# Tap products turned in half-width pieces and dealt in thirds between sampling taps, in a fused deformable and quantised convolution kernel

**Trace summary.** How to read it: one execution, slowest core, us unless ns; L and a number is a source line. 1 busy time by engine, 2 the same in 40 slices (tenths; PEclk the granted TensorE clock), 3 DMA queues, 4 the chain that set the end, 5 groups by cost and what they waited for, 6 DMA issues and landing times.

```text
span 101.0 us, 1884 instructions
## 1 busy us (share of the span) xinstructions
PE 84.4 (84%) x750; PEld 61.2 (61%) x750; DVE 65.0 (64%) x178; ACT 54.8 (54%) x96; POOL 5.0 (5%) x10
## 2 busy tenths in 40 slices
PE   5989998994699999999998899999846959698400
PEld 2344664562699999999987799556322438284100
DVE  1135389999599926950004953498689795857970
ACT  5003564999979219929997002540547154453770
POOL 7401100000000000000000120000000000000000
PEclk9999999999669999999999999999999999999985
DMA  2999400000000000000000000000000000000056
GB/s 24 316 342 313 184 0 0 0 6 0 0 0 0 6 0 0 6 6 0 0 0 0 6 0 0 0 0 6 0 0 0 0 0 0 0 6 3 0 187 229
DMA packets 3273, 4.15 MB, mean 41 GB/s; under 512 B 256, under 2 KB 2688, under 8 KB 3264
## 3 DMA queue, kind: packets, MB, share of 16 engines
q1 hardware_dynamic: 2992, 3.76, 11.5%
q10 hardware_dynamic: 272, 0.26, 0.7%
HBM read 2.98 MB, written 1.05 MB: 40 GB/s over the span
## 4 chain that ended last, share of the span: by engine, by line
PE 52%; ACT 23%; DVE 18%; issue 3%; DVEq 0%; ACTq 0%
PE acc L438 13%; PE slot L427 11%; ACT g_cols L658 6%; PE slot L318 6%; PE acc L553 5%; PE slot L458 4%; ACT v_sb L629 3%; DVE g_cols L964 3%; PE acc L329 3%; ACT g_cols L743 3%; ACT hats L622 2%; PE slot L354 2%; ACT hats L620 2%; ACT pad L712 2%; DVE hats L809 1%
## 5 line engine op out<-in xcount | busy, mean ns | idle before, releaser
L838 DVE TENSOR_TENSOR g_rows<-hats 128x2304 f32<-128x2304 f32 x8 | 20.3, 2553 | 3.9 <-PE slot L427 3.8
L658 ACT ACTIVATE g_cols<-slot 128x768 f32<-128x768 f32 x24 | 17.5, 835 | 6.8 <-PE slot L427 6.8
L427 PE MATMUL slot<-consts_sb,g_rows 128*128 128x128 f32 x144 | 18.5, 291 | 2.2 <-ACT v_sb L647 2.0
L427 PEld LDWEIGHTS slot<-consts_sb,g_rows 128*128 128x128 f32 x144 | 17.2, 151 | 3.2 <-ACT v_sb L647 2.3
L438 PE MATMUL acc<-g_cols,v_sb 128*64 128x128 f32 x288 | 17.3, 275 | 0.0
L438 PEld LDWEIGHTS acc<-g_cols,v_sb 128*64 128x64 f32 x288 | 15.6, 137 | 0.9 <-issue 0.7
L318 PE MATMUL slot<-zeros 128*128 128x512 bf16 x53 | 14.7, 413 | 1.2 <-DVE zeros L762 1.2
L318 PEld LDWEIGHTS slot<-zeros 128*128 128x128 bf16 x53 | 5.2, 106 | 6.9 <-issue 2.6
L778 DVE TENSOR_SCALAR var<-slot 128x1 f32<-128x1 f32 x4 | 1.1, 286 | 10.0 <-PE slot L337 10.0
L712 ACT ACTIVATE pad<-g_cols 64x256 bf16<-64x256 int8 x8 | 3.3, 417 | 4.8 <-DVE g_cols L964 4.7
L354 PE MATMUL slot<-feat,woff_sb 128*64 128x256 f32 x36 | 4.7, 385 | 0.0
(11 more groups left out here) (122 smaller groups left out, 127.4 us busy)
## 6 DMA issues: line engine op xcount, KB each, us to landing
out<-g_cols SPq DMA_DIRECT2D x4, 256.0 KB, 2.3
x_sb<-x SPq DMA_DIRECT2D x3, 256.0 KB, 4.3
wq_sb<-wq SPq DMA_DIRECT2D x1, 484.5 KB, 6.6
woff_sb<-woff SPq DMA_DIRECT2D x1, 288.0 KB, 5.7
w_sb<-w SPq DMA_DIRECT2D x1, 288.0 KB, 5.9
x_sb<-x ACTq DMA_DIRECT2D x1, 256.0 KB, 3.3
w_sb<-w SPq DMA_DIRECT2D x1, 256.0 KB, 6.8
consts_sb<-consts SPq DMA_DIRECT2D x1, 232.0 KB, 5.7
```

The lines of the kernel that those rows point to most:

```text
L427: mm = nc.tensor.transpose(slot[slot_of[j]][:, at:at + P], g_rows[i % 3][:, k, ROWS_Q * q:ROWS_Q * q + ROWS_Q, :], ident)
L658: nc.scalar.activation(g_cols[t][h][:, per * j:per * j + per, :], slot[(1, 2, 0)[j]][:, 0:per * P].rearrange("p (k n) -> p k n", k=per), A ...
L838: tt(g_rows[i % 3][:], hats[:, t, h, 1].unsqueeze(3).to_broadcast([P, TAPS, H, W]), hats[:, t, h, 0].unsqueeze(2).to_broadcast([P, TAPS, H ...
```

**Timings so far.**

- median of 3 runs: 103.17 us (102.76 to 103.23)
- profiled execution: time, span: 102.77 us, 101.0 us
- TensorE (PE) busy: 84.4 us, 84%
- VectorE (DVE) busy: 65.0 us, 64%
- ScalarE (ACT) busy: 54.8 us, 54%
- granted TensorE clock, 26.0 to 32.5 us: 0.74 of full speed
- chain that ended last: PE 52%, ACT 23%, DVE 18%

**Task.**

```python
out = relu(group_norm(conv(x, w1)))               # 256 -> 64 channels, "GN1"
om  = conv(out, w_off, pad=1) + b_off             # 27 = 9 x-offsets, 9 y-offsets, 9 masks
py, px = grid_y + off_y, grid_x + off_x           # per tap k and pixel
sampled = bilinear_sample(out, py, px) * sigmoid(om[:, 18:])
out = einsum('bckhw,ock->bohw', sampled, w2)      # over channels and the 9 taps
out = relu(group_norm(out))                       # "GN2"
out = relu(group_norm(conv(out, w3)) + x)         # "GN3", 64 -> 256 channels
out = quantised_block(out)                        # 1x1, depthwise 3x3, 3x3, 1x1
```

**Change tried.** Each [128 x 128] transpose becomes two, one for each half of the 128 partitions (64 output pixels each), which read 64 rows and write 64 columns into separate PSUM banks of the slot. The thirds of all units form one list: units 0 to 5 whole, then units 6 and 7 alternating by thirds. TensorE deals single thirds between single taps of the samples. Two idle matmuls stand behind the first six thirds. VectorE makes the hats of tile 1 itself, in two operations, and the products of the last tile in six pieces; the hats of tiles 2 and 3 stay on ScalarE, but move behind its copies of v and among its copies of thirds. The GN2 statistics of the first half (moments, pair sums, variance, scale, square root, normalisation) move ahead of the last turns, and the load of the square root's table moves ahead of all copies of thirds. The weight preparation of the second block (sign, magnitude, factor) is spread among the copies.

```diff
--- before.py
+++ after.py
@@ -51,6 +51,8 @@
 T = B2 * NQ
 ROWS_Q = H // NQ
 PER_SLOT = 3
+SLOT_OF = (1, 2, 0)
+IDLE_FIRST = 2
 TURNS = TAPS // PER_SLOT
 
 TAPS_A = 5
@@ -58,6 +60,21 @@
 V_MAIN = BANK // CB
 
 UNITS = T * HALVES
+
+
+WHOLE = UNITS - HALVES
+THIRDS = tuple((i, j) for i in range(WHOLE) for j in range(TURNS)) + tuple(
+    (WHOLE + h, j) for j in range(TURNS) for h in range(HALVES))
+
+
+def third_after(t, k):
+
+    return THIRDS.index((HALVES * t + 1, k // PER_SLOT)) + 1
+
+
+def products_before(i, j):
+
+    return i + 1 if i < WHOLE else WHOLE + HALVES * j + i - WHOLE + 1
 HP, WP = H + 2, W + 2
 EPS = 1e-5
 QMAX = float(2 ** 15 - 1)
@@ -264,6 +281,10 @@
         def image(t):
             return t.rearrange("p (y x) -> p y x", y=H)
 
+        def sums_of(n, b2):
+
+            return acc[0][:, N:N + 8] if n == 3 else small[b2][:, 0:8]
+
         def rows(h):
             return slice(CB * h, CB * h + CB)
 
@@ -333,8 +354,8 @@
             def pair_sums(n, b2):
 
                 pe.wait_ge(mv_ready, n)
-                nc.tensor.matmul(small[b2][:, 0:2], avg2, mv[:, b2, 0, :], start=True, stop=True)
-                nc.tensor.matmul(small[b2][:, 4:5], dev2, mv[:, b2, 0, 0:1], start=True, stop=True
+                nc.tensor.matmul(sums_of(n, b2)[:, 0:2], avg2, mv[:, b2, 0, :], start=True, stop=True)
+                nc.tensor.matmul(sums_of(n, b2)[:, 4:5], dev2, mv[:, b2, 0, 0:1], start=True, stop=True
                                  ).then_inc(sums_done, 1)
 
             pe.wait_ge(first_in, 16)
@@ -409,30 +430,31 @@
             mm.then_inc(v_done, 1)
 
 
-            slot_of = (1, 2, 0)
-
-            def turn(i):
-
-                pe.wait_ge(g_ready, i + 1)
-                for j in range(TURNS):
-                    if i == 0:
-
-                        pe.wait_ge(v_ready, (1, 6, 2 * T + 1)[j])
-                    else:
-
-                        pe.wait_ge(g_copied, TURNS * (i - 1) + j + 1)
-                    for k in range(PER_SLOT * j, PER_SLOT * j + PER_SLOT):
-                        for q in range(NQ):
-                            at = P * (NQ * (k - PER_SLOT * j) + q)
-                            mm = nc.tensor.transpose(slot[slot_of[j]][:, at:at + P],
-                                                     g_rows[i % 3][:, k, ROWS_Q * q:ROWS_Q * q + ROWS_Q, :], ident)
-                    mm.then_inc(turned, 1)
+            def turn(n):
+
+                i, j = THIRDS[n]
+                pe.wait_ge(g_ready, products_before(i, j))
+                if n < TURNS:
+
+                    pe.wait_ge(v_ready, (1, 6, 2 * T + 1)[n])
+                else:
+
+                    pe.wait_ge(g_copied, n - TURNS + 1)
+                for k in range(PER_SLOT * j, PER_SLOT * j + PER_SLOT):
+                    for q in range(NQ):
+                        at = CB * (NQ * (k - PER_SLOT * j) + q)
+                        for r in range(HALVES):
+                            mm = nc.tensor.transpose(
+                                slot[SLOT_OF[n % TURNS]][:, BANK * r + at:BANK * r + at + CB],
+                                g_rows[i % 3][rows(r), k, ROWS_Q * q:ROWS_Q * q + ROWS_Q, :],
+                                ident[rows(r), CB * r:CB * r + CB])
+                mm.then_inc(turned, 1)
 
             def sample(t, first_tap, last_tap):
 
                 b2, at = t // NQ, P * (t % NQ)
                 for k in range(first_tap, last_tap + 1):
-                    pe.wait_ge(g_copied, TURNS * (HALVES * t + 1) + k // PER_SLOT + 1)
+                    pe.wait_ge(g_copied, third_after(t, k))
                     for q in range(NQ):
                         for h in range(HALVES):
                             mm = nc.tensor.matmul(
@@ -441,14 +463,35 @@
                                 start=(k == 0 and q == 0), stop=(k == TAPS - 1 and q == NQ - 1))
                 return mm
 
-            for i in range(3):
-                turn(i)
-            sample(0, 0, TAPS - 1)
-            turn(3)
-            turn(4)
-            sample(1, 0, TAPS - 1).then_inc(sampled, 1)
-            for i in range(5, UNITS):
-                turn(i)
+            for n in range(2 * TURNS):
+                turn(n)
+            idle(IDLE_FIRST, acc[1][:])
+
+            sample(0, 0, 2)
+            for n, first_tap, last_tap in ((6, 3, 3), (7, 4, 4), (8, 5, 5), (9, 6, 6), (10, 7, 7), (11, 8, 8)):
+                turn(n)
+                sample(0, first_tap, last_tap)
+            sample(1, 0, 2)
+            for n, first_tap, last_tap in ((12, 3, 3), (13, 4, 4), (14, 5, 5), (15, 6, 6), (16, 7, 7)):
+                turn(n)
+                sample(1, first_tap, last_tap)
+            turn(17)
+            sample(1, 8, 8).then_inc(sampled, 1)
+            sample(2, 0, 0)
+            turn(18)
+            sample(2, 1, 2)
+            turn(19)
+            pair_sums(3, 0)
+            sample(2, 3, 3)
+            turn(20)
+            sample(2, 4, 5)
+            turn(21)
+            sample(2, 6, 6)
+            turn(22)
+            sample(2, 7, 7)
+            turn(23)
+            sample(2, 8, 8)
+            sample(3, 0, 1)
 
 
             def conv3(b2):
@@ -494,21 +537,15 @@
                                  start=True, stop=False, skip_group_check=True)
 
 
-            sample(2, 0, 3)
-
-            pe.wait_ge(g_copied, TURNS * (UNITS - 1) + 2)
-            pair_sums(3, 0)
-            sample(2, 4, 7)
             pe.wait_ge(w3_in, 16)
 
-            pe.wait_ge(g_copied, TURNS * UNITS)
+            pe.wait_ge(g_copied, len(THIRDS))
             conv3(0)
-            sample(2, 8, 8)
-            sample(3, 0, 2)
+            sample(3, 2, 5)
             eight_means(0)
-            sample(3, 3, 4)
+            sample(3, 6, 7)
             eight_vars(0)
-            sample(3, 5, 8).then_inc(sampled, 1)
+            sample(3, 8, 8).then_inc(sampled, 1)
             idle(IDLE[3], spare)
             pair_sums(5, 1)
             idle(IDLE[4], spare)
@@ -615,10 +652,10 @@
 
             def distance(t):
 
-                a.wait_ge(diff_ready, t)
+                a.wait_ge(diff_ready, t - 1)
                 v = hats[:, t].rearrange("p h a k y -> p (h a k y)")
                 nc.scalar.activation(v, v, ACT.Abs).then_inc(abs_ready, 1)
-                a.wait_ge(abs_ready, t)
+                a.wait_ge(abs_ready, t - 1)
                 nc.scalar.activation(v, v, ACT.Relu, bias=one_sb[:, 0:1], scale=-1.0).then_inc(relu1_ready, 1)
 
             v_banks = [small[0], small[1], acc[0][:], acc[1][:]]
@@ -634,13 +671,10 @@
             make_mask(0)
             copy_om_rest(1)
             copy_v(0)
-            distance(1)
             copy_v(1)
             copy_omt(1)
             for i in range(2, 2 * T):
                 copy_v(i)
-                if i in (4, 5):
-                    distance(i - 2)
 
             a.wait_ge(v_done, 2 * T + 1)
             for h in range(HALVES):
@@ -649,26 +683,36 @@
                                                 "p (b q o) -> p b q o", b=B2, q=NQ), ACT.Copy)
             last.then_inc(v_ready, 1)
 
-            def copy_g(i):
-
-                t, h = i // HALVES, i % HALVES
-                for j in range(TURNS):
-                    a.wait_ge(turned, TURNS * i + j + 1)
-                    per = PER_SLOT * NQ
-                    nc.scalar.activation(g_cols[t][h][:, per * j:per * j + per, :],
-                                         slot[(1, 2, 0)[j]][:, 0:per * P].rearrange("p (k n) -> p k n", k=per),
-                                         ACT.Copy).then_inc(g_copied, 1)
-
-            for i in range(UNITS):
-                copy_g(i)
-                if i == 4:
+            def copy_g(n):
+
+                i, j = THIRDS[n]
+                per = PER_SLOT * NQ
+                a.wait_ge(turned, n + 1)
+                src = slot[SLOT_OF[n % TURNS]][:].rearrange("p (r n) -> p r n", r=HALVES)[:, :, 0:per * CB]
+                dst = g_cols[i // HALVES][i % HALVES][:, per * j:per * j + per, :]
+                nc.scalar.activation(dst.rearrange("p k (r n) -> p k r n", r=HALVES),
+                                     src.rearrange("p r (k n) -> p k r n", k=per), ACT.Copy).then_inc(g_copied, 1)
+
+            nc.scalar.preload_act_table(ACT.Sqrt)
+            for n in range(len(THIRDS)):
+                copy_g(n)
+                if n == 5:
+                    distance(2)
+                if n == 8:
                     a.wait_ge(wq_in, 16)
                     nc.scalar.activation(wq_sign[:], wq_sb[:], ACT.Sign).then_inc(sign_ready, 1)
+                if n == 11:
+                    distance(3)
+                if n == 13:
                     nc.scalar.activation(wq_mag[:], wq_sb[:], ACT.Abs).then_inc(sign_ready, 1)
-            a.wait_ge(sign_ready, 2)
-            nc.scalar.activation(wq_mag[:], wq_mag[:], ACT.Identity, scale=SQRT2, bias=tiny_sb[:, 0:1]
-                                 ).then_inc(sign_ready, 1)
-            nc.scalar.preload_act_table(ACT.Sqrt)
```

(63 more changed lines are left out.)

**Effect.** New time over old: 0.971, so faster.

| | before | after |
|---|---|---|
| median | 103.2 us (102.76 to 103.44) | 100.44 us (99.62 to 101.23) |
| ratio to before | | 0.971, 95% interval 0.964 to 0.978 |
| profiled execution: time, span | 102.77, 101.0 us | 99.62, 97.8 us |
| start of the first samples | 32.47 us | 27.41 us |
| end of the samples | 63.69 us | 59.67 us |

By these medians the change gains 2.8 us, where 7.2 us were forecast. The four executions of the kernel before in this table are as long as the slower of two groups that it shows in the later runs (102.3 to 103.3 us at a mean granted clock of 0.966 to 0.973, against 100.8 to 101.8 us at 0.983 to 0.988), and two further comparisons of the same two kernels, which go by the faster executions, give ratios of 0.978 and 0.980, a gain of about 2 us.

A forecast was written before the change was run, and what follows sets the result against it. TensorE sets the pace until the samples end, VectorE's products until about 36 us; an end at 52 to 55 us with the 37.3 us tail saves 8 to 11.5 us, less 2 us: 96.0 us, range 92.5 to 100.5.

The forecast's parts named there:

- 7.2 us were forecast: Whole kernel: saving 8 to 11.5 us, less 2 us for queue stalls and a falling clock, giving 96 us.
- a tap at 0.45 us: Samples left behind unit 5: 21 taps at 0.45 us each, beside nine thirds at 0.34 to 0.73 us.
- the forecast's bounds: Turns: two half transposes cost 57 ns if fully overlapped, 122 ns by the nearest existing form, against 113 ns whole.
- The story by which the change would have come out slower: Turns: each half costs as much as a whole; 18 thirds take 24 us, time about 109 us; slower 0.09.
- VectorE's products pace TensorE until about 36 us: Samples stretch from about 25.7 us: VectorE's products, 2.55 us each, put unit 5 at about 36 us.
- 52 to 55 us: End after unit 5: 21 taps, nine thirds, then conv3 and GN3 sums, 3 us; ScalarE's copies reach 51 to 52.
- 8 to 11.5 us: Whole kernel: saving from the earlier end, with the tail kept at 37.3 us, before 2 us are taken off.
- The start of the samples: First samples: v ready some 4 us earlier, but they wait for copies, to about 25.7 us.
- The tail: After the samples' end: the tail of 37.3 us stays unchanged.
- the 3.8 us before conv3: Kernel before: GN2 chain with a table load runs exposed behind the last copies, about 3.8 us up to 55.8 us.
- the surer gain: Order of work: tile 1's hats off ScalarE make v ready some 4 us earlier; surer than the turns' nothing to half.

**Why the prediction was wrong: right direction, but the dealing was priced at nothing.**

**The main cause.** The forecast summed the turns (transposes, three taps to a third) and the samples (matmuls over source pixels, tap by tap) at their rates in long runs, a tap at 0.45 us, and left out what TensorE pays to go from one to the other. A tap dealt alone between thirds took 0.59 us. With single thirds dealt between single taps TensorE goes there and back eighteen times, at 0.30 us each, 5.4 us in all; the kernel before does so twice. Three measurements show it: with the same matmuls dealt by two thirds and two taps, a round trip fewer took 0.30 us off each 2.22 us, and the kernel took 98.03 us; alternating twice as often it took 104.42 us, with 0.29 us more for each of twelve added round trips; and with whole transposes in the place of halves a third took 0.29 us longer while the eight samples behind it took the same 0.59 us, of which 0.15 us is the switch. So the price belongs to the switch and not to the half transposes. That all of the 5.4 us could be had back is not shown: with whole units of turns and whole tiles of samples TensorE waited for copies and products in the profiled execution, and the times, 98.93 to 101.76 us, settle nothing.

The Trainium skill, "TensorEngine Tiling (Array Packing)", section "Key Properties", says: "Changing tiling mode (not just tile) drains the TensorE". By that rule each way of a round trip drains it here, as the traces show the turns on 64*128 (halves) or 128*128 (whole) and the samples on 128*64; the traces agree with a price of about 0.15 us each way, though no run here shows that the drain and nothing else makes it.

**The price was in the profile before.** There 36 transposes took 4.08 us, and 72 samples 4.08 us. But its chain also has six whole transposes right behind samples:

```profile
44.71 0.82 PE slot L427 x6
```

So 30 more cost 3.26 us, 109 ns each, and about 0.16 us was paid once; spread over 36 it looks like 113 ns each, and nothing shows. With whole transposes dealt by thirds, six took 0.81 us as well. A rate from a long run holds its start-up cost in hidden form, and the forecast cut the runs to a sixth and a ninth.

**The half transposes: near the cheap end of the forecast's bounds.** The forecast took a pair of halves at 57 to 122 ns. Two thirds of halves in a row took 0.90 us where one took 0.52 us: 12 more cost 0.38 us, 63 ns a pair, against 109 ns for a whole one. The story by which the change would have come out slower, each half as dear as a whole because its weights still have 128 columns, is refuted by that number. The Trainium skill, "TensorE: Matmul & The Clock Gate", section "LDWEIGHTS (loading the stationary operand)", has the load's time go by columns (columns / 1.2 ns). An estimate by it is 107 ns for a load of 128 columns, and the trace agrees, with 109 ns for a whole transpose and its load; for two such loads one after the other it is 213 ns, and the 63 ns of a pair of halves show that the loads do not add up that way here.

**What paces the stretch: wrong.** The forecast had VectorE's products pace TensorE until about 36 us, with 21 taps and nine thirds left behind that. VectorE had the sixth unit ready at 35.2 us as said, but TensorE was behind it: at 37.2 us it began the thirteenth third, with twelve thirds and 24 taps left. From 24 us on TensorE waited for products only once, 0.2 us of a weight load; VectorE waited for TensorE (1.0 us before products) and for the hats from ScalarE (2.4 us). The samples ended at 59.67 us, where the forecast had 52 to 55 us. (Against the 63.7 us of the kernel before those bounds save 8.7 to 11.7 us, not the 8 to 11.5 us that the forecast wrote; the slip is small.)

**The start of the samples: 1.7 us too early.** Forecast 25.7 us, measured 27.41 us. The two idle matmuls and the gap before them took 0.97 us of it. The granted clock was 0.70 of full speed from 24 to 26 us and 0.50, 1.2 GHz, from 26 to 28 us; the first 24 samples took 1.86 us, against 1.46 us (with whole transposes dealt by thirds) and 1.53 us (without the two idle matmuls) in executions where the clock held. What makes it fall stays open. Without the two idle matmuls TensorE was busy 1.17 us from 24 to 26 us and the clock held; in another execution of the change it was busy the same 1.17 us and the clock fell after 26 us. The chain ahead of the samples also runs over the load of the square root's table, 1.28 us from 21.88 us, which the change put in front of all copies of thirds; no run puts it back alone, so what that costs is not shown.

**The tail did not stay as it was.** It went from 37.3 to 38.1 us. The GN3 variance of the first half now has 8 samples behind it, and had 32; VectorE is still normalising that half until 60.7 us, so the statistics of the second half end late, and the pair sums begin 1.65 us after the samples' end where it was 0.97 us. With the halves alone in the kernel before, where 32 samples still stand behind it, the tail was 37.3 us.

**GN2: not as exposed as said.** The forecast called the 3.8 us before conv3 exposed. The stretch of the kernel before shows TensorE at work in 3.14 of them, on samples that it had left:

```profile
52.00:55.80 3.80, 3.14 (x50) 2.71 (x46) 1.48 (x7) 3.10 (x4) 0.00 (x0) 1.00 0.00 0
```

so moving the chain forward could bring about 0.7 us, by an estimate from this line.

**Where the gain came from.** With the halves alone in the kernel before it took 100.46 us, beside 99.43 us for the change on the same chip: ratios to the kernel before of 0.989 (0.983 to 0.994) and 0.980 (0.968 to 0.991). So the halves bring about 1% by themselves; in another execution of them the samples ended 2.5 us earlier, counted from the first copy of a third, and ScalarE's copies were on the chain from that copy on. The rest of the change, dealt by single thirds and taps, adds about 1 us by the medians, but the intervals overlap. Dealt by two thirds and two taps the same rest is worth 2.5 us: 98.03 us, ratio 0.967 (0.959 to 0.974), beside 100.56 us, ratio 0.991 (0.986 to 0.995), for the halves alone on that chip. So the order of the work, which the forecast called the surer gain, does bring something, and the six round trips that single pieces add, 1.76 us in the traces, are most of the difference between the two. How it divides between dealing, hats and early GN2 stays open: undoing the dealing alone gave 101.41 us, but with executions from 98.93 to 101.76 us.

**What to carry to other kernels.**

When work of two kinds is interleaved on TensorE, price the switch: take the time of a short run and of a long run of each kind, and the difference from the rate is paid at each entry, here 0.15 us. Then deal in fewer, larger pieces where the buffers between the engines allow: with three slots, two thirds at a time took 98.03 us, where one took 99.4 to 100.4 us in runs on other chips. A transpose of 128 rows is worth splitting onto the two row halves, but look which engine sets the pace once it is short.

**What was not expected of the hardware.**

- Two transposes on the two row halves, with 64 columns each and separate PSUM banks, took 63 ns where one of 128 x 128 took 109 ns.
- A switch between transposes and samples took about 0.15 us each way, the same for transposes of the whole array and for those on row halves.
- The granted clock ahead of the samples differed between executions with the same work before them: with TensorE busy 1.17 us from 24 to 26 us in both, it stayed at 2.4 GHz in one, where the first 24 samples took 1.53 us, and fell to 1.2 GHz after 26 us in the other, where they took 2.66 us.
